# Gated cross-attention and expert FFN on 8 cores: another order of the work, six large loads under way, gates that wait by expert

### What is the reference?

```python
def reference(x, ctx_512, g_xattn, g_ffn, Wq, bq, Wk, bk, Wv, bv, Wo, bo, w1, w3, w2):
    # x (8, 256, 256), ctx (8, 256, 128), 16 heads of 16; fp32
    q, k, v = layernorm(x) @ Wq + bq, ctx @ Wk + bk, ctx @ Wv + bv      # then split by head
    attn = softmax(einsum('bhqd,bhkd->bhqk', q, k) * 0.25, axis=-1)
    x = x + tanh(g_xattn[0]) * (einsum('bhqk,bhkd->bhqd', attn, v) @ Wo + bo)
    # FFN: 8 experts, each with 32 of the 256 rows of a batch element; d_ff 704
    y = layernorm(x).reshape(8, 8, 32, 256)
    gate, up = einsum('becd,edf->becf', y, w1), einsum('becd,edf->becf', y, w3)
    h = silu(gate) * up
    return x + tanh(g_ffn[0]) * einsum('becf,efd->becd', h, w2).reshape(8, 256, 256)
```

### What does the change do?

TensorE: the first x transposes come ahead of `project_k(0, 0)`; the first maxima directly follow `project_q(0, 0)`; the maxima 11, 8, 9 come ahead of `score_two(0, 1)`, and `turn_shift(1)` directly follows it; `weigh_values(4)` moves behind `project_out(0)`; parts of `down(0)` and `down(1)` move ahead of the gates and transposes of the second batch element. ScalarE and VectorE exchange copies: `copy_shift(1)`, both first copies of xT and `keys(0, 0)` go to VectorE, `queries(0, 1)`, two `keys` and `copy_shift(2)` go to ScalarE. The tenants of the PSUM banks are dealt anew. Each w13 load (still one expert's 352 KB) has a semaphore of its own, on which only that expert's matmuls wait, and SyncE holds a load back until the one six places ahead of it in the list of large loads has landed. Left out of the diff are the tenants and the texts of the small copy helpers.

```diff
--- before.py
+++ after.py
@@ -112,22 +112,23 @@
 
 
         TENANTS = [
...
-        SCORED = [0, 1, 2, 3, 4, 5, 6, 7, 8, 9, 10, 11, 14, 15, 12, 13]
-        REDUCED = [0, 1, 3, 2, 5, 7, 4, 6, 10, 11, 8, 9, 15, 14, 13, 12]
+        SCORED = [0, 1, 2, 3, 6, 7, 4, 5, 11, 8, 9, 10, 15, 14, 12, 13]
+        REDUCED = [2, 1, 3, 0, 6, 4, 7, 5, 11, 9, 8, 15, 14, 10, 12, 13]
 
...
@@ -160,9 +161,10 @@
         x_loaded = sems("x_loaded", NB)
         wq_loaded, w1_loaded = sem("wq_loaded"), sem("w1_loaded")
         wv_loaded, wo_loaded = sem("wv_loaded"), sem("wo_loaded")
-        w13_loaded = sems("w13_loaded", CHUNKS)
-        W13_PIECES = 4
+
+        w13_loaded = sems("w13_loaded", CHUNKS, DT, NE)
         w2_loaded = sems("w2_loaded", CHUNKS)
+        IN_FLIGHT = 6
 
         ident_zero, ident_ready, identb_ready = sem("ident_zero"), sem("ident_ready"), sem("identb_ready")
         eps_ready, mask_ready = sem("eps_ready"), sem("mask_ready")
@@ -197,14 +199,24 @@
 
         @block.sync
         def _(sp):
-            def load_w13(c, k, piece):
-                experts = slice(piece * NE // W13_PIECES, (piece + 1) * NE // W13_PIECES)
-                cols = 2 * FC * NE // W13_PIECES
-                sp.dma_start(w13[:, c, k, experts].rearrange("p e t f -> p (e t f)"),
-                             w13_in[c, k, :, piece * cols:(piece + 1) * cols]).then_inc(w13_loaded[c], 16)
+
+
+            under_way = []
+
+            def after_earlier_loads():
+                if len(under_way) >= IN_FLIGHT:
+                    sp.wait_ge(under_way.pop(0), 16)
+
+            def load_w13(c, k, e):
+                after_earlier_loads()
+                sp.dma_start(w13[:, c, k, e].rearrange("p t f -> p (t f)"),
+                             w13_in[c, k, :, e * 2 * FC:(e + 1) * 2 * FC]).then_inc(w13_loaded[c][k][e], 16)
+                under_way.append(w13_loaded[c][k][e])
 
             def load_w2(c):
+                after_earlier_loads()
                 sp.dma_start(w2a[:, c].rearrange("p e m n -> p (e m n)"), w2a_in[c]).then_inc(w2_loaded[c], 16)
+                after_earlier_loads()
                 sp.dma_start(w2b[:, c].rearrange("p e n -> p (e n)"), w2b_in[c]).then_inc(w2_loaded[c], 16)
 
             sp.dma_start(x0_sb[:], x_in[0]).then_inc(x_loaded[0], 16)
@@ -215,12 +227,14 @@
             sp.dma_start(ctx1_sb[:], ctx_in).then_inc(ctx_loaded, 16)
             sp.dma_start(wv[:], wv_in).then_inc(wv_loaded, 16)
             for k in range(DT):
-                for piece in range(W13_PIECES):
-                    load_w13(0, k, piece)
+                for e in range(NE):
+                    load_w13(0, k, e)
+            after_earlier_loads()
             sp.dma_start(wo_sb[:], wo_in).then_inc(wo_loaded, 16)
+            under_way.append(wo_loaded)
             for k in range(DT):
-                for piece in range(W13_PIECES):
-                    load_w13(1, k, piece)
+                for e in range(NE):
+                    load_w13(1, k, e)
             for c in range(CHUNKS):
                 load_w2(c)
             for b in range(NB):
...
             grow_gates()
             log1(0)
             inv_std1(0)
-            copy_xT_half(0)
-            keys(0, 0)
             log1(1)
             inv_std1(1)
-            copy_second_xT()
+            keys(0, 1)
+            keys(1, 0)
+            keys(1, 1)
+            queries(0, 1)
             values(0)
+            queries(1, 0)
+            copy_shift(0)
             queries(1, 1)
-            keys(1, 0)
-            copy_shift(0)
-            queries(1, 0)
             values(1)
             exp(0)
             exp(1)
-            copy_shift(1)
             exp(2)
             exp(3)
+            copy_shift(2)
             copy_u(0)
             exp(4)
             exp(5)
@@ -392,16 +398,15 @@
             sigmoid_inverse(1)
             log2(1)
             inv_std2(1)
-            copy_hT(1)
-            copy_last_hT(0)
-            copy_last_hT(1)
-            copy_hT(0)
+            copy_x2T(1)
             sigmoid_exp(2)
             sigmoid_ln(2)
+            copy_last_hT(1)
             sigmoid_inverse(2)
             sigmoid_exp(3)
             sigmoid_ln(3)
             sigmoid_inverse(3)
+            copy_hT(1)
 
         @block.vector
         def _(dve):
...
             stats1(0)
+            invert_gates()
             join1(0)
-            invert_gates()
+            norm_half(0)
             norm_half(1)
-            norm_half(0)
+            copy_xT_half(0)
+            copy_xT_half(1)
             stats1(1)
+            keys(0, 0)
+            first_queries(0)
+            first_queries(1)
             join1(1)
-            copy_xT_half(1)
-            first_queries(0)
+            dve.wait_ge(negmax_zero, 1)
+            two_max(2)
             norm_second()
-            first_queries(1)
-            queries(0, 1)
-            dve.wait_ge(negmax_zero, 1)
-            two_max(0)
             two_max(1)
             two_max(3)
-            keys(0, 1)
-            two_max(2)
+            copy_second_xT()
+            two_max(0)
+            two_max(6)
+            two_max(4)
+            two_max(7)
             two_max(5)
-            two_max(7)
-            keys(1, 1)
-            two_max(4)
-            two_max(6)
-            two_max(10)
             two_max(11)
+            two_max(9)
+            copy_shift(1)
             two_max(8)
-            two_max(9)
             two_max(15)
             two_max(14)
+            two_max(10)
+            two_max(12)
             two_max(13)
-            two_max(12)
-            copy_shift(2)
             invert(0)
             divide(0)
             copy_shift(3)
@@ -585,16 +583,17 @@
             hidden(0)
             norm2(1)
             hidden(1)
-            copy_x2T(1)
+            copy_hT(0)
+            copy_last_hT(0)
             gate(2)
             hidden(2)
             gate(3)
             hidden(3)
+            copy_hT(2)
             copy_last_hT(3)
-            copy_hT(2)
             copy_last_hT(2)
+            finish(0)
             copy_hT(3)
-            finish(0)
             finish(1)
 
         @block.tensor
@@ -791,12 +790,12 @@
 
             def gate_up(n, t):
                 b, c = FFN_ORDER[n]
-                need(w13_loaded[c], 16 * DT * W13_PIECES)
                 need(x2T_ready[b])
                 after_tenant(("gate", "up")[t], n)
                 for k in range(DT):
                     for e in range(NE):
                         rows = slice(e * TOK, (e + 1) * TOK)
+                        need(w13_loaded[c][k][e], 16)
                         last = pe.matmul((gate_ps, up_ps)[t][n][rows, :], x2T[:, b, k, rows],
                                          w13[:, c, k, e, t, :], start=(k == 0), stop=(k == DT - 1))
                 last.then_inc((gate_done, up_done)[t], 1)
@@ -829,39 +828,40 @@
                     last.then_inc(down_done[b], 1)
 
             warm(WARM)
-            project_k(0, 0)
             transpose_x_half(0)
             transpose_x_half(1)
+            project_k(0, 0)
             project_q(0, 0)
-            project_q(0, 1)
             score_maxima(0, 1, 2, 3)
-            project_v(0)
-            transpose_second_x()
             project_k(0, 1)
             project_k(1, 0)
+            project_k(1, 1)
+            project_q(0, 1)
+            transpose_second_x()
+            project_v(0)
+            score_maxima(6, 7, 4, 5)
+            turn_shift(0)
+            project_q(1, 0)
+            project_v(1)
             project_q(1, 1)
-            score_maxima(4, 5, 6, 7)
-            project_q(1, 0)
-            turn_shift(0)
-            project_k(1, 1)
-            project_v(1)
+            score_maxima(11, 8, 9)
             score_two(0, 1)
-            score_maxima(8, 9, 10, 11)
             turn_shift(1)
-            score(2, 14, 15)
+            score_maxima(10, 15)
+            score(2, 14)
             score(3, 12, 13)
             weigh_values(0)
+            turn_shift(2, QUAD)
             weigh_values(1)
-            turn_shift(2, QUAD)
             weigh_values(2)
             weigh_values(3)
             score_two(4, 5)
             transpose_u(0)
             turn_shift(3)
-            weigh_values(4)
             transpose_attn(0)
             score_two(6, 7)
             project_out(0, QUAD)
+            weigh_values(4)
             weigh_values(5)
             weigh_values(6)
             weigh_values(7)
@@ -873,18 +873,19 @@
             project_out(1, QUAD)
             gate_up(0, 1)
             gate_up(1, 1)
+            transpose_hidden(0)
             transpose_x2(1)
-            transpose_hidden(0)
             transpose_hidden(1)
+            down(0, range(0, FT - 1))
             gate_up(2, 0)
+            down(0, range(FT - 1, FT))
             gate_up(3, 0)
             gate_up(2, 1)
             gate_up(3, 1)
-            down(0, range(0, FT - 1))
+            down(1, range(0, FT - 1))
```

(67 more changed lines are left out.)

### What did one profiled run look like?

The page is one execution under the profiler, slowest core; times in us unless marked ns, Lnnn a source line. Parts: engine busy times, 40 slices in busy tenths (PEclk is TensorE's granted clock), DMA queues, the critical chain, the costliest instruction groups (busy, mean ns, idle before and its releaser), DMA issues.

```text
span 53.1 us, 1449 instructions; the slowest of 8 cores (52.0 to 53.2 us)
## 1 busy us (share of the span) xinstructions
PE 45.7 (86%) x615; PEld 27.9 (53%) x615; DVE 27.4 (51%) x63; ACT 24.7 (47%) x51; POOL 4.0 (8%) x15
## 2 busy tenths in 40 slices
PE   4999549999999299996999579999999999999900
PEld 2336336887965097964757253454355334666300
DVE  2556473994990999903405523449940176443030
ACT  4541700068667909548859740985237980000000
POOL 4640000000000019300000000000000000000000
PEclk9999999999999999999999999999999999999997
DMA  0698998999989999999999999982000000000202
GB/s 0 148 194 180 241 237 242 307 331 295 303 285 371 323 330 367 303 329 303 329 351 328 304 290 321 299 213 83 25 12 0 12 0 6 0 0 13 98 5 93
DMA packets 4263, 10.46 MB, mean 197 GB/s; under 512 B 480, under 2 KB 1632, under 8 KB 4000
## 3 DMA queue, kind: packets, MB, share of 16 engines
q1 hardware_dynamic: 4256, 10.36, 65.0%
HBM read 10.10 MB, written 0.26 MB: 195 GB/s over the span
## 4 chain that ended last, share of the span: by engine, by line
PE 65%; DMA 9%; DVE 8%; ACT 7%; SPq 3%; issue 2%
PE psum L800 14%; PE psum L826 10%; DMA w_sb<-in_early 9%; PE psum L690 7%; PE psum L729 6%; ACT probs L288 6%; PE psum L757 5%; PE psum L781 4%; PE psum L679 4%; PE psum L671 3%; PE psum L810 3%; PE psum L720 3%; PE psum L651 3%; DVE x L468 2%; PE psum L789 2%
## 5 line engine op out<-in xcount | busy, mean ns | idle before, releaser
L451 DVE TENSOR_REDUCE negmax<-psum 128x2 bf16<-128x512 f32 x16 | 10.1, 689 | 2.8 <-PE psum L690 2.7
L800 PE MATMUL psum<-w,x2T 128*32 128x352 f32 x128 | 10.3, 462 | 0.1
L288 ACT ACTIVATE probs<-psum 128x1024 f32<-128x1024 f32 x8 | 7.9, 1022 | 3.2 <-PE psum L729 3.1
L800 PEld LDWEIGHTS psum<-w,x2T 128*32 128x32 f32 x128 | 3.9, 109 | 4.9 <-issue 3.5
L690 PE MATMUL psum<-ks,qm 32*128 32x256 f32 x64 | 5.7, 392 | 0.0
L729 PE MATMUL psum<-qm,ks 32*128 32x256 f32 x64 | 5.2, 377 | 0.0
L757 PE MATMUL psum<-probs,v_sb 128*32 128x128 f32 x128 | 4.4, 275 | 0.6 <-ACT probs L288 0.6
L618 PE MATMUL psum<-const-bfloat16-1.0 128*128 128x512 bf16 x9 | 4.0, 629 | 0.8 <-PEq L956 0.8
L826 PE MATMUL psum<-w2a,hidT 128*32 128x256 f32 x64 | 4.2, 379 | 0.0
L757 PEld LDWEIGHTS psum<-probs,v_sb 128*32 128x32 f32 x128 | 3.3, 110 | 1.5 <-ACT probs L288 1.0
L690 PEld LDWEIGHTS psum<-ks,qm 32*128 32x128 f32 x64 | 3.9, 184 | 0.4
(11 more groups left out here) (87 smaller groups left out, 60.5 us busy)
## 6 DMA issues: line engine op xcount, KB each, us to landing
w<-in_w SPq DMA_DIRECT2D x16, 352.0 KB, 10.4
w2a<-in_w2a SPq DMA_DIRECT2D x2, 1024.0 KB, 17.2
w2b<-in_w2b SPq DMA_DIRECT2D x2, 384.0 KB, 20.2
wo_sb<-in_wo SPq DMA_DIRECT2D x1, 384.0 KB, 10.9
out<-fin SPq DMA_DIRECT2D x2, 128.0 KB, 1.9
kin_sb<-in_early SPq DMA_DIRECT2D x1, 192.0 KB, 2.5
w_sb<-in_early SPq DMA_DIRECT2D x1, 192.0 KB, 4.9
x_sb<-in_early SPq DMA_DIRECT2D x1, 132.0 KB, 2.2
```

What stands on the lines that cost most here:

```text
L288: act.activation(probs[:, n].rearrange("p i t r q -> p (i t r q)"), sT_ps[n].rearrange("p i c -> p (i c)"), ACT.Exp, scale=SCALE).then_inc ...
L451: dve.tensor_reduce(both, max_ps[u], AX_X, ALU.max, negate=True).then_inc(max_done, 1)
L800: last = pe.matmul((gate_ps, up_ps)[t][n][rows, :], x2T[:, b, k, rows], w13[:, c, k, e, t, :], start=(k == 0), stop=(k == DT - 1))
```

### How fast was the old version?

| | before |
|---|---|
| time, median of 3 runs | 56.68 us (54.99 to 56.71) |
| the profiled execution: its time | 55.04 us |
| its span, slowest core (all cores) | 53.2 us (52.0 to 53.2) |
| granted TensorE clock, mean of each core | 0.992 to 1.000 of full speed |
| TensorE busy with matmuls | 45.7 us, 86% of the span |
| VectorE busy | 27.4 us, 51% |
| ScalarE busy | 24.7 us, 47% |
| HBM read by the core | 10.10 MB |
| 16 loads of w13 (in_w), median issue to landing | 10.4 us |

### Faster or slower?

Slower: a run takes 1.7% more time than it did.

The change made the kernel slower: 55.91 us median (55.78 to 56.00, four runs). The kernel before took 54.85 to 56.71 us in its four runs; its upper runs were disturbed ones, so the comparison takes the undisturbed runs alone, and their ratio is 1.0169, interval [1.0113, 1.0225]. That is 0.93 us on 55.0 us.

The account below looks back on a forecast made before the run. It took TensorE, busy 86% of its span, as the bound, so only filled holes pay: 0.9 + 0.4 - 0.4 - 0.2 = 0.7 us off the profiled 55.04 us, giving 54.4 us, between 53.6 and 55.8 us.

Parts of the forecast that it names:

- the list of TensorE's holes: Waits in TensorE's work before: 1.1 us for wq, 0.9 us for the second shift, 0.6 us for the first normed x2.
- The gain of 0.9 us for the copy of the second shift: Copy moved to VectorE no longer stands behind two exps of 1.94 us together on ScalarE: up to 0.9 us gained.
- the later exp: First exps on ScalarE start about a microsecond later than 16.3 us, handing back some 0.2 us of the gain.
- The cover for the first queries: The project_q of 0.61 us between q and the first maxima no longer stands there: 0.4 us charged as loss.
- The output projected ahead of weighing the fifth group: First output's projection fills perhaps 0.4 of the 0.6 us that TensorE waits for the first batch element's normed x2.
- Downs and gates change places: From 39 us to the end TensorE has no hole, so downs moved ahead of gates only exchange places: no gain.
- the early wait for wq stays: TensorE's 1.1 us wait until wq lands at 6.8 us remains, as no load of the early inputs moves.
- The loads bring nothing: Waits by expert and six loads under way gain nothing, since no matmul waits for a large load before.
- no matmul waits for a large load: Reading of TensorE's waits in the profile before, given as the reason that the load changes gain nothing.
- The strongest rival: ScalarE, copying queries, values and a shift before its first exp, becomes the middle's chain; no chance of its own given.

### Why was the prediction wrong?

It forecast 54.4 us, 1.2% faster, in a range of 53.6 to 55.8 us; the kernel took 55.91 us and was 1.7% slower. Its sum was that of TensorE's holes: each wait of that engine that the new order fills, less what the new order adds.

**The step that failed first: the list of TensorE's holes was taken to be complete.** The sum counted the waits that the profile of before shows, and a wait that it doesn't show came into being. TensorE ran out of instructions in the middle of the first weighing of the values, on four of eight cores, for 0.25 to 0.82 us by the profile and up to 1.2 us with what follows; one such core sets the kernel's time. That is the main cause of the 1.7%. Its next instructions come as a packet of 16 KB through the DMA engines, which were 96% busy with weights. It is shown from three sides. With the loads alone changed in the old order no core stood still and the ratio to the kernel before was 0.9988, [0.9955, 1.0021]; with the new order and all loads under way TensorE stood still again, and it was 1.0156. With forty records more (matmuls and weight loads of TensorE) ahead of the work the standstill came forty records earlier in the work, at the same 430th record from the start. And with the new order kept and the weights held back until 11 of the 16 maxima were computed, the instruction packet of each core started at 16.4 to 17.4 us instead of 19.1 to 21.1 us, no core stood still, and the ratio was 0.989, [0.974, 1.004].

The list was short of two waits that the profile of before does show, both behind exps of ScalarE (core 4: engine, line, releaser, us in total, times, longest):

```profile
PE psum L757 <- ACT probs L288: 0.6, 2, 0.4
PE psum L709 <- ACT probs L288: 0.3, 1, 0.3
```

Both are gone in the new order. They are small beside the standstill, and no run tells what each was worth.

**The gain of 0.9 us for the copy of the second shift.** Moved from ScalarE to VectorE, the copy did become free of the exps and its wait is gone, but the scores behind it started no earlier: 11.97 us behind the first `project_q` after, 11.72 us before. They need the PSUM bank that the first exp (exp 0) frees as well. Timelines, after on core 2 and then before on core 4 (start, us, engine, line, operation, idle before and its releaser):

```profile
6.75 0.71 PE L670 MATMUL psum<-xT,wq_sb 128*128 128x128 f32 x4 [0.88 <-DMA wq_sb<-in_early]
...
15.31 0.81 ACT L321 ACTIVATE qm<-psum,bqm,mask 128x128 f32<-128x128 f32 x2 [0.23 <-PE psum L670]
...
17.55 1.94 ACT L302 ACTIVATE probs<-psum 128x1024 f32<-128x1024 f32 x2 [0.95 <-PE psum L728]
...
18.72 0.39 PE L719 MATMUL psum<-shift,const-bfloat16-1.0 32*128 32x512 bf16 x2
```

```profile
6.85 0.71 PE L671 MATMUL psum<-xT,wq_sb 128*128 128x128 f32 x4 [1.10 <-DMA wq_sb<-in_early]
...
18.57 0.39 PE L720 MATMUL psum<-shift,const-bfloat16-1.0 32*128 32x512 bf16 x2 [0.91 <-ACT shift L331]
```

Exp 0 starts at 10.80 us instead of 9.45 us, since the first scores take over the bank of the last queries. Counted again from the first `project_q`, the new order has TensorE project these at 7.9 us, where the kernel before projects its last ones at 6.05 us, and ScalarE's copy of 0.8 us can only follow. The prediction saw the later exp and charged 0.2 us for it; it was 1.35 us late and took back the whole 0.9 us. This term alone turned the forecast gain of 0.7 us into nearly none. Where the first scores were put ahead of the three maxima, exp 0 still started at 10.80 us: the maxima do not delay it, the late queries do.

**The cover for the first queries, charged 0.4 us.** This is the matmul that used to stand between the first queries and the first maxima. About right in size: the new wait is 0.5 us. It does not come on top of the late exp, though: TensorE has no other wait from there to the scores of that exp, so the 0.5 us is part of its 1.35 us. With everything up to there taken together the first weighing starts 14.1 us behind the first `project_q`, against 14.0 us before.

**The output projected ahead of weighing the fifth group, 0.4 us.** About right: from the scores of unit 4 to the transposes of the first x2 it is 7.58 us against 7.88 us, 0.3 us less, with a new wait of 0.7 us for the divided attention inside. The wait for x2 itself fell from 0.6 to 0.2 us, as forecast.

**Downs and gates change places, and the early wait for wq stays.** The prediction gave both nothing, and that was right: from the transposes of the first x2 to the last down it is 19.66 against 19.62 us, and the first `project_q`, which waits for wq, starts at 5.9 to 6.8 us, against 5.7 to 6.9 us before.

**The loads bring nothing.** Gates that wait by expert and six loads under way gained nothing, as forecast: 0.9988 with the loads alone. But "no matmul waits for a large load" was too narrow a question: the weights share the DMA engines with TensorE's instructions.

**The strongest rival, ScalarE as the chain with exps 1.5 us late and an end at 56.4 us.** The exps were 1.35 us late, near to it, yet that ended in no gain rather than in a loss: the cores without a standstill are 0.1 us faster than before. The loss has the other cause, and that 55.91 us lies near 56.4 us is chance. (By the rival's own numbers, 1.5 us on 55.04 us, it would be 56.5 us.)

What stays open is why this order gets the packet later. No view shows the moment at which the packet is asked for, but it can be measured from TensorE's 174th record, 256 ahead of the standstill, which TensorE passes 0.4 us later than before. From there to the start of the packet it is 3.0 to 4.1 us in the kernel before (mean 3.6) and 3.4 to 5.4 us after (mean 4.7). With the weights held back until 12 maxima were computed it is 1.5 to 1.7 us on all eight cores, which suggests that most of that time is spent waiting behind weights. Some of the increase is the loads: with the loads alone changed the mean is 4.2 us. The order's own part is open; without the group of two maxima the packet came 7 us behind that record (mean), and nothing here explains it. What the order does do is to use the instructions up sooner: from the 174th to the 430th record TensorE takes 6.7 us after and 7.1 us before, so the packet has 0.4 us less to come.

### What carries over to other kernels?

A TensorE program of small matmuls, full of instructions and running beside loads that keep the DMA engines over 90% busy, can run dry of instructions; a wait put down to "issue" in the midst of a run of equal matmuls, on some cores only, is the sign, and the instruction queue's packet shows when its supply came. Measure cores from a common event and count records up to the standstill: a fixed count across kernels says "instructions", a fixed place in the work says "dependency". And a hole that a wait leaves is only worth its length if the next thing awaited behind it, here the exp that frees the bank, comes earlier too.

### What did the runs show of the hardware?

- The standstill at TensorE's 430th record ended 2.2 to 2.5 us after the 16 KB instruction packet started (2.7 us once), in four kernels, for packets from 19.5 to 25.8 us. A second one, at the 682nd record, showed in three kernels and ended 2.4 to 2.9 us after the next packet started. On core 2 of the changed kernel the packet's share of 6.0% of 16 engines in one microsecond is one engine for 0.96 us.
- A group of four, three or two maxima units took TensorE about the same time (core 2 of the changed kernel): 1.15 us (16 records), 1.14 us (12) and 1.17 us (8). The units of a group lie on different rows of the array and run side by side, so a group of two is half empty.
- With the warm-up cut from nine matmuls of 512 columns to five and 24 small ones, and a gap of 0.9 to 1.5 us ahead of the first transposes, the first group of maxima took 2.09 us on seven cores instead of 1.15 us. The length of the gap alone does not tell them apart: core 4, which kept its speed, had 0.98 us. On core 2 the granted clock shows it, on core 0 it reads 1.00 over the same slow stretch. Windows of core 2 (stretch, length, busy and records of PE, PEld, DVE, ACT and POOL, clock, DMA share, GB/s):

```profile
8.00:10.00 2.00, 1.52 (x16) 1.30 (x16) 0.68 (x3) 0.50 (x2) 0.00 (x0) 0.50 0.99 279
10.00:12.00 2.00, 2.00 (x12) 1.24 (x5) 1.29 (x3) 0.25 (x1) 0.00 (x0) 0.50 1.05 328
12.00:14.00 2.00, 2.00 (x8) 1.73 (x7) 0.93 (x2) 1.17 (x3) 0.00 (x0) 0.50 1.03 308
```

  0.50 is the lower of the two levels, 1.2 GHz. The half-speed stretch costs more than the whole change: the first weighing started 16.3 to 17.8 us behind `project_q` on seven cores, and 14.1 us on the one core that kept its clock.
